# Adaptive layer norm, two attentions and eight experts: the engines' work in slot tables, and the last group of heads by another route

### Which function is being tuned?

```python
mod = (silu(c) @ wmod).reshape(8, 6, 1, -1)
sa, ca, ga, sb, cb, gb = (mod[:, i] for i in range(6))
ga, gb = sign(ga) * maximum(abs(ga), 0.25), sign(gb) * maximum(abs(gb), 0.25)   # sign is +1 at 0
h = layernorm(x) * (1 + ca) + sa
x = x + ga * attention(h, Wq, bq, Wk, bk, Wv, bv, Wo, bo)     # causal, 16 heads of 8
h = layernorm(x) * (1 + cb) + sb                              # f in the kernel
y = h + attention(layernorm(h) * ln1_g + ln1_b, w_qkv, b_qkv, w_o, b_o)     # no mask
h3 = layernorm(y) * ln2_g + ln2_b
ew = softmax over the top 2 of (h3 @ gate_w + gate_b), 0 elsewhere          # 8 experts
moe = sum_e ew[:, e] * (relu(h3 @ W1[e] + b1[e]) @ W2[e] + b2[e])           # 512 hidden
out = x + gb * (y + moe)
```

### What does the change do?

The shared loop of steps is replaced by one table for each engine and layer that says what stands in which slot. The last group's route is new: its sums come from a product of the exponentials with a block of ones, which leaves the sum of each head in all its 32 partitions, and its values are multiplied by the reciprocals of these without being turned. They then meet a second block of output weights, whose rows are laid out in the same padded way, as a second product into the same bank. The final transposes take the other three groups beside zeros in the last one's place. VectorE, not ScalarE, now copies the third group's values and writes yT. The product that gives the gates is cut into four of 128 columns, which stand later in layer 0, and the masks, the gates' work on GpSimd and the splits are put in another order (two splits early, five between the layers, one behind them). The blocks of `keep_clock` in the layers are gone, and between the layers there are 60 in place of 80. The small columns are loaded through ScalarE's queue.

```diff
-CLOCK = (20, 2, 6, 80, 6, 30, 6)
-KEEP = [[0] * HEADS,
-        [0] * HEADS]
-TAIL = [{16: 4, 17: 2, 18: 2, 20: 3, 21: 2}, {16: 3, 17: 4, 18: 4}]
-TAIL_Y, TAIL_WO = (2, 1), (3, 7)
-
-PLACED_AT = {1: 1, 4: 2, 8: 3}
-STACKED_AT = {2: 1, 5: 2, 9: 3}
-SPLIT_AT = {GH * g + GH: g for g in range(GROUPS)}
-SHIFTED_AT = {5: 0, 9: 1, 13: 2, 16: 3}
-SECOND_AT = {**{n + LAG: (n,) for n in range(9)}, 15: (9, 10), 16: (11,), 17: (12, 13), 18: (14, 15)}
-VALUES_AT = {11: ((0, 0),), 12: ((0, 1),), 15: ((1, 0), (1, 1)), 18: ((2, 0), (2, 1)), 19: ((3, 0), (3, 1))}
-Y_OUT_AT = {13: 0, 16: 1, 19: 2, 20: 3}
-Y_TURNED_AT = {14: 0, 17: 1, 20: 2, 21: 3}
-Y_NORMAL_AT = {15: 0, 18: 1, 20: 2, 21: 3}
-STEPS = 22
-
-FILL = 5
-
-GATES_AT = 8
+CLOCK = (20, 2, 6, 60, 6, 30, 6)
+
+PE_SLOTS = (49, 45)
+PE_ROWS = ({0: 0, 2: 1, 3: 2, 5: 3, 6: 4, 7: 5, 9: 6, 10: 7, 13: 8, 16: 9, 19: 10, 21: 11, 25: 12, 27: 13, 30: 14, 33: 15},
+           {0: 0, 2: 1, 3: 2, 5: 3, 6: 4, 7: 5, 9: 6, 10: 7, 14: 8, 16: 9, 18: 10, 20: 11, 22: 12, 27: 13, 29: 14, 32: 15})
+PE_PLACE = ({1: 1, 4: 2, 11: 3},
+            {1: 1, 4: 2, 12: 3})
+PE_SHIFT = ({8: 0, 18: 1, 29: 2, 39: 3},
+            {8: 0, 17: 1, 26: 2, 36: 3})
+PE_COLS = ({12: 0, 14: 1, 17: 2, 20: 3, 22: 4, 24: 5, 26: 6, 28: 7, 32: 8, 34: 9, 36: 10, 38: 11, 43: 12, 44: 13, 46: 14, 47: 15},
+           {11: 0, 13: 1, 15: 2, 19: 3, 21: 4, 23: 5, 25: 6, 28: 7, 31: 8, 33: 9, 35: 10, 37: 11, 39: 12, 40: 13, 42: 14, 43: 15})
+PE_MOD = ({15: 0, 23: 1, 40: 2, 42: 3},
+          {})
+PE_VALUES = ({31: 0, 35: 1, 45: 2},
+             {24: 0, 34: 1, 41: 2})
+PE_TURN = ({37: 0, 41: 1, 48: 2},
+           {30: 0, 38: 1, 44: 2})
+ACT_SLOTS = (32, 31)
+ACT_V_OUT = ({0: 0},
+             {0: 0})
+ACT_STACK = ({1: 0, 2: 1, 3: 2, 6: 3},
+             {1: 0, 2: 1, 3: 2, 7: 3})
+ACT_SPLIT = ({4: 0, 8: 1, 15: 2, 22: 3},
+             {4: 0, 8: 1, 14: 2, 22: 3})
+ACT_SHIFT = ({5: 0, 11: 1, 18: 2, 26: 3},
+             {5: 0, 11: 1, 18: 2, 25: 3})
+ACT_EXPS = ({7: 0, 9: 1, 10: 2, 12: 3, 13: 4, 14: 5, 16: 6, 17: 7, 20: 8, 21: 9, 24: 10, 25: 11, 28: 12, 29: 13, 30: 14, 31: 15},
+            {6: 0, 9: 1, 10: 2, 12: 3, 13: 4, 15: 5, 17: 6, 19: 7, 20: 8, 21: 9, 24: 10, 26: 11, 27: 12, 28: 13, 29: 14, 30: 15})
+ACT_Y_OUT = ({19: 0, 23: 1},
+             {16: 0, 23: 1})
+ACT_MOD = ({27: 0},
+           {})
+DVE_SLOTS = (29, 24)
+DVE_STACK = ({0: 0, 2: 1, 8: 2, 12: 3},
+             {0: 0, 2: 1, 8: 2, 13: 3})
+DVE_MAX = ({1: 0, 3: 1, 4: 2, 5: 3, 6: 4, 7: 5, 9: 6, 10: 7, 11: 8, 13: 9, 14: 10, 15: 11, 16: 12, 17: 13, 18: 14, 19: 15},
+           {1: 0, 3: 1, 4: 2, 5: 3, 6: 4, 7: 5, 9: 6, 10: 7, 11: 8, 12: 9, 14: 10, 15: 11, 16: 12, 17: 13, 18: 14, 19: 15})
+DVE_NORM = ({20: 0, 21: 1, 28: 2},
+            {20: 0, 21: 1, 23: 2})
+DVE_GATES = ({22: 0, 23: 1, 24: 2, 25: 3, 27: 4},
+             {})
+DVE_LAST_Y = ({26: 0},
+              {22: 0})
 
 POOL_MASKED = 3 * GH
 
 GA, SB, CB, GB = range(4)
 
 C_COL, BQ, BK, BV, G1, B1, G2, B2, ONES, NV = 0, 1, 3, 5, 7, 8, 9, 10, 11, 12
-SPLITS_EARLY, SPLITS_IN_L0 = 2, 3
+SPLITS_EARLY, SPLITS_LATE = 2, 1
...
-        w_out = [sb(f"w_out{L}", [P, C]) for L in range(2)]
-        w_out_ga = sb("w_out_ga", [P, C])
+        w_out = [sb(f"w_out{L}", [P, 2, C]) for L in range(2)]
+        w_out_ga = sb("w_out_ga", [P, 2, C])
+        all_ones = sb("all_ones", [P, 32])
...
             sp.dma_start(x_in[:, :, :], x_v).then_inc(x_landed, 16)
-            sp.dma_start(cols[:, :], io["cols"]).then_inc(cols_in, 16)
...
-            pool.tensor_tensor(expert_rows[:, :, :], ident[0:2 * E, 0:E][:, :, None].to_broadcast([2 * E, E, P]),
-                               ident[0:2 * E, E:2 * E][:, :, None].to_broadcast([2 * E, E, P]), ALU.add).then_inc(consts, 1)
-            pool.iota(iota_e[:, :], pattern=[[1, E]], base=0, channel_multiplier=0,
-                      allow_small_or_imprecise_dtypes=True).then_inc(consts, 1)
+            pool.memset(all_ones[:, :], 1.0).then_inc(y_cleared, 1)
+            for L in range(2):
+                pool.memset(y_norm[L][:, :, HEADS - GH:HEADS, :], 0.0).then_inc(y_cleared, 1)
...
+            act.dma_start(cols[:, :], io["cols"]).then_inc(cols_in, 16)
...
             def attention(L):
                 hT_out(L)
                 highs_out(L)
-                k_stack_out(L, 0)
-                for n in range(STEPS):
-                    if n == 0:
+                for slot in range(ACT_SLOTS[L]):
...
+                    elif slot in ACT_STACK[L]:
+                        k_stack_out(L, ACT_STACK[L][slot])
...
+                    elif slot in ACT_MOD[L]:
+                        mod_out()
...
+            def last_y_out(L):
+
+                g = GROUPS - 2
+                done = L * (GROUPS - 1) + g
+                dve.wait_ge(av_full, L * GROUPS + g + 1)
+                dve.wait_ge(y_full, done - 1)
+                dve.tensor_copy(y_sb[done % 2][:, :], values_bank(g)[:, 0:T]).then_inc(y_sb_done, 1)
...
+            def yT_out(L):
+
+                dve.wait_ge(y2T_full, L + 1)
+                dve.tensor_scalar(yT[L][:, :], turn_bank[:, 0:T], cols[:, BV + L:BV + L + 1], None, ALU.add).then_inc(yT_done, 1)
...
+                dve.wait_ge(sums_full, L + 1)
+                dve.reciprocal(last_inv[:, :], k_bank[:, 0:T]).then_inc(last_inv_done, 1)
+                yT_out(L)
+                dve.wait_ge(last_inv_done, L + 1)
+                dve.wait_ge(av_full, L * GROUPS + GROUPS)
+                dve.tensor_tensor(last_yT[L][:, :], av_bank[:, 0:T], last_inv[:, :], ALU.mult).then_inc(last_yT_done, 1)
...
+            def over_keys(ps, L, n, values):
+
+                c = n % GH
+                p = probs[:, n % RING, :, :].rearrange("p t q -> p (t q)")
+                for t in range(NT):
                     if L == 0 and t == 1:
-                        ins = pe.matmul(ps[:, P:T], v_pad[L][:, t, n, :], p[:, T:T + P], start=False, stop=True,
+                        ins = pe.matmul(ps[32 * c:32 * (c + 1), P:T], values[t], p[:, T:T + P], start=False, stop=True,
                                         tile_position=(0, 32 * c), skip_group_check=True)
                     else:
-                        ins = pe.matmul(ps, v_pad[L][:, t, n, :], p[:, T * t:T * (t + 1)], start=(t == 0), stop=(t == 1),
+                        ins = pe.matmul(ps[32 * c:32 * (c + 1), 0:T], values[t], p[:, T * t:T * (t + 1)], start=(t == 0), stop=(t == 1),
                                         tile_position=(0, 32 * c), skip_group_check=True)
-                if t == NT - 1:
-                    ins.then_inc(av_full, 1)
+                return ins
...
+            def last_sums(L):
+
+                pe.wait_ge(y_cleared, 1)
+                if L == 0:
+                    pe.wait_ge(mod_done, 1)
+                pe.wait_ge(k_stacked, L * GROUPS + GROUPS)
+                pe.wait_ge(cols_free, L * HEADS + HEADS)
+                for n in range(HEADS - GH, HEADS):
+                    ins = over_keys(k_bank, L, n, [all_ones[:, :]] * NT)
+                ins.then_inc(sums_full, 1)
+
+            def last_values(L):
+
+                pe.wait_ge(y_sb_done, L * (GROUPS - 1) + GROUPS - 2)
+                for n in range(HEADS - GH, HEADS):
+                    ins = over_keys(av_bank, L, n, [v_pad[L][:, t, n, :] for t in range(NT)])
+                ins.then_inc(av_full, 1)
...
+            def modulation(m):
+
+                if m == 0:
+                    pe.wait_ge(silu_done, 2)
+                    pe.wait_ge(wmod_in[1], 16)
+                    pe.wait_ge(k_stacked, GROUPS)
+                ins = pe.matmul(k_bank[:, C * m:C * (m + 1)], silu_bc[:, :], wmod[:, C * (2 + m):C * (3 + m)], start=True, stop=True)
+                if m == 3:
+                    ins.then_inc(mod_full, 1)
...
-                for n in range(STEPS):
-                    if n in TAIL[L]:
-
-                        pe.wait_ge(k_stacked, L * GROUPS + GROUPS)
-                        keep_clock(TAIL[L][n], k_bank)
-                    if n < HEADS:
-                        scores_rows(L, n)
-                    if n in PLACED_AT:
-                        place_parts(L, PLACED_AT[n])
-                    for h in SECOND_AT.get(n, ()):
-                        if L == 0 and h == 0:
-                            pe.wait_ge(mod_done, 1)
-                        scores_cols(L, h)
-                    if n in SHIFTED_AT:
-                        shift_queries(L, SHIFTED_AT[n])
-                    for g, t in VALUES_AT.get(n, ()):
-                        weighted_values(L, g, t)
-                    if n in Y_TURNED_AT:
-                        y_transposes(L, Y_TURNED_AT[n])
-
-                keep_clock(TAIL_Y[L], k_bank)
+                for slot in range(PE_SLOTS[L]):
+                    if slot in PE_ROWS[L]:
+                        scores_rows(L, PE_ROWS[L][slot])
...
+                last_sums(L)
                 pe.wait_ge(shift_done, L * GROUPS + GROUPS)
-                pe.wait_ge(y_done, L * GROUPS + GROUPS)
```

(160 more changed lines are left out.)

26 lines of the change are left out of this document (12 added, 14 removed).

### Where does the old version spend its time?

One profiled execution on the slowest core, in us unless ns is written; L12 is line 12 of the kernel. 1 busy time (PEld: TensorE's weight loads), 2 busy tenths in 40 slices (PEclk: granted clock), 3 DMA queues, 4 the chain that ended last, 5 costly groups with the idle time before them and its releaser, 6 DMA issues.

```text
span 140.9 us, 1987 instructions; the slowest of 8 cores (136.0 to 140.9 us)
## 1 busy us (share of the span) xinstructions
PE 126.6 (90%) x691; PEld 87.8 (62%) x691; DVE 62.3 (44%) x179; ACT 56.3 (40%) x133; POOL 57.7 (41%) x68
## 2 busy tenths in 40 slices
PE   6399999999999988778989999999757999999993
PEld 1376676846665644355866566454326899999882
DVE  6525644353400025646643434010254596776671
ACT  4443422433414311033144436244201968777720
POOL 7490997224449002399999910000041000232240
PEclk9999955555555569998555555555896999999999
DMA  3779532200000400003000000000000000000001
GB/s 63 186 139 332 221 143 66 93 2 0 0 0 0 156 0 0 2 0 120 29 0 0 5 0 0 0 0 0 5 0 0 0 0 2 5 0 0 0 2 37
DMA packets 3050, 5.67 MB, mean 40 GB/s; under 512 B 592, under 2 KB 1888, under 8 KB 3040
## 3 DMA queue, kind: packets, MB, share of 16 engines
q1 hardware_dynamic: 2896, 5.48, 12.8%
q10 hardware_dynamic: 144, 0.07, 0.2%
HBM read 5.41 MB, written 0.13 MB: 39 GB/s over the span
## 4 chain that ended last, share of the span: by engine, by line
PE 49%; issue 20%; POOL 17%; DVE 6%; DMA 3%; ACT 3%; POOLq 1%; SPq 0%; DVEq 0%; ACTq 0%
POOL W_low L304 8%; PE bank L999 7%; POOL W_high L301 7%; PE bank L1042 6%; PE bank L853 4%; PE bank L875 3%; PE bank L891 3%; PE bank L921 3%; PE bank L852 3%; DMA cols<-in_cols 3%; PE bank L816 2%; PE bank L772 2%; PE bank L854 2%; POOL rstd L296 2%; PE bank L934 1%
## 5 line engine op out<-in xcount | busy, mean ns | idle before, releaser
L447 ACT ACTIVATE probs<-bank 128x384 f32<-128x384 f32 (+1 forms) x32 | 16.8, 544 | 24.1 <-PE bank L892 13.8
L304 POOL TENSOR_TENSOR W_low<-W,W_high 128x1024 fp32r<-128x1024 f32 x8 | 18.8, 2350 | 0.6
L772 PE MATMUL bank<-warm 128*128 128x512 bf16 (+3 forms) x53 | 16.8, 426 | 1.1 <-DVE warm L534 1.1
L296 POOL TENSOR_TENSOR rstd<-var_eps,minus_half 128x2 f32<-128x2 f32 x4 | 2.8, 708 | 34.4 <-DVE var_eps L545 34.4
L301 POOL TENSOR_TENSOR W_high<-W,one 128x1024 fp32r<-128x1024 f32 x8 | 15.1, 1893 | 3.7 <-DMA W<-in_experts 3.7
L624 DVE TENSOR_REDUCE peak<-bank 128x2 f32<-128x512 f32 x16 | 10.8, 691 | 13.2 <-PE bank L857 13.0
L503 ACT ACTIVATE probs<-bank,cols 128x256 f32<-128x256 f32 x32 | 13.3, 467 | 5.6 <-PE bank L999 5.6
L715 DVE TENSOR_TENSOR k_stack<-probs,q_stack 128x512 fp32r<-128x512 f32 x16 | 11.7, 736 | 5.7 <-ACT q_stack L510 5.4
L630 DVE RECIPROCAL y_inv<-bank 128x8 f32<-128x8 f32 x8 | 1.6, 206 | 23.6 <-PE bank L934 23.6
L921 PE MATMUL bank<-probs,v_pad 128*32 128x256 f32 x96 | 12.1, 634 | 0.0
L621 DVE TENSOR_REDUCE peak<-bank 128x1 f32<-128x128 f32 x16 | 4.7, 292 | 14.8 <-PE bank L854 14.8
(11 more groups left out here) (184 smaller groups left out, 289.6 us busy)
## 6 DMA issues: line engine op xcount, KB each, us to landing
W<-in_experts SPq DMA_DIRECT2D x8, 512.0 KB, 5.9
wmod<-in_L_wmod SPq DMA_DIRECT2D x1, 256.0 KB, 4.3
w_in<-in_w_in SPq DMA_DIRECT2D x1, 192.0 KB, 3.7
w_in<-in_L_ffn_w_qkv SPq DMA_DIRECT2D x1, 192.0 KB, 6.5
rows_bc<-in_rows SPq DMA_DIRECT2D x1, 132.0 KB, 5.1
x_in<-in_x SPq DMA_DIRECT2D x1, 128.0 KB, 2.3
wmod<-in_L_wmod SPq DMA_DIRECT2D x1, 128.0 KB, 3.5
w_out<-in_L_attn_Wo SPq DMA_DIRECT2D x1, 64.0 KB, 4.0
```

Of the source, the lines that this page charges most:

```text
L304: pool.tensor_tensor(W_parts[1][:, e, :], W[:, e % W_RING, :], W_parts[0][:, e, :], ALU.subtract).then_inc(w_low, 1)
L447: act.activation(p[:, 0:width], col_bank[n % 2][:, 0:width], ACT.Exp, scale=SCALE).then_inc(cols_free, 1)
L772: pe.matmul(ps[:, 0:P * m], warm[:, :], warm[:, None, :].to_broadcast([P, m, P]), start=True, stop=True)
```

### How fast was the old version?

| what | value |
| --- | --- |
| time, median of 3 runs | 142.56 us (142.37 to 142.6) |
| profiled execution, its time and its span | 142.65 us and 140.9 us |
| spans of the 8 cores | 136.0 to 140.9 us |
| mean granted clock, slowest and quickest core | 0.745 and 0.787 |
| TensorE (PE) busy | 126.6 us, 90% of the span |
| VectorE (DVE), ScalarE (ACT), GpSimd (POOL) busy | 62.3, 56.3, 57.7 us |

### Did it help?

Change in run time: +6.4%.

The kernel after takes 151.47 us (151.07 to 152.0, 4 runs), beside 142.47 us of the kernel before in the same comparison: a ratio of 1.0643, 95% interval 1.0582 to 1.0705, so 9.0 us slower where 3.2 us faster were forecast. A few single runs on both sides, with one die slower than the other, are not in the ratios.

What follows compares the result with a forecast made beforehand. The prediction took the attention layers to be bound by TensorE at 1.2 GHz, so only gaps could close: 142.6 - 1.8 (layer 0) - 1.0 (layer 1) - 0.4 (start) = 139.4 us, with 136.4 to 142.2 us held 8 times in 10.

Steps and rivals of the forecast that it cites:

- I count zero: Layer 0: the gate product moves from a fast stretch into a slow one, other work moves forward; counted as zero.
- the expert splits stay off the path: Around the layers: GpSimd's reordered expert splits were claimed not to lie on the critical path; no time counted.
- those 3.2 us: Whole kernel: the forecast saving, from 1.8 us in layer 0, 1.0 us in layer 1 and 0.4 us at the start.
- The net in layer 0: Layer 0: 4.0 us of fillers, transposes and waits go, 2.2 us of sums and products are added; 1.8 us saved.
- that term: Layer 1: 0.6 us net from removed and added work, plus 0.4 us a better order may close; 1.0 us saved.
- The step that sets the sums' reciprocal and product at 0.45 us: End of layer 0: the product with the reciprocals, ahead of the second output product, was counted as 0.45 us added.
- The start: Kernel start: columns leave on ScalarE's queue, so their landing and everything behind on the first queue come some 0.4 us earlier.
- The strongest way to slower: Layer ends: without fillers the higher clock returns later behind each layer or drops sooner ahead of layer 1; 143.6 us.
- Its other half: Ahead of layer 1: with the fillers gone, the higher clock drops sooner; part of the slower case of 143.6 us.
- The 20 fewer blocks between the layers: Between the layers: removed fillers run in time that waits for VectorE and GpSimd anyway; no time counted.

### Why was the prediction wrong?

The forecast was 139.4 us, within 136.4 to 142.2; measured were 151.5 us. The loss has two causes, and both were steps that the prediction set to zero.

**The main cause is the gate product's move out of its place ahead of the first scores.** The prediction said that it went from a fast stretch to a slow one while other work moved forward, "I count zero". Two things were missed. The product stood where TensorE otherwise waits for ScalarE's copy of the keys: without it TensorE idles 0.61 us there on every core, and the granted clock falls from the level of 2.4 GHz to that of 1.2 GHz at 12 to 18 us in place of 16 to 23. The higher level had lasted 6.8 to 10.2 us before this fall and now lasts 3.4 to 6.8 us, and one core does not reach it ahead of layer 0 at all. The layer runs on at the lower level, so layer 0 grew from 40.3 to 45.7 us. And the four pieces take 2.3 us of TensorE's time at the lower level, where the one product took 0.86 us. With GpSimd's order put right, the product put back in front, and its copy on ScalarE behind the keys' copy, the kernel takes 142.64 us; without the product put back it takes 147.57. That is 4.9 us. The reverse agrees: the kernel before with this move and what hangs on it (the gates' copy later, GpSimd's masks ahead of its work on the gates) takes 147.59 us, 5.0 more. That it is the empty place and not only where the pieces run is shown by 0.64 us of useless products in the gap, with the pieces left late: 3.0 us came back, of the 5.1 that GpSimd's order (below) does not explain. How the clock weighs such a gap stays open. With the product in front but its copy ahead of the keys' copy, the gap is 1.1 us and stands behind the product; the clock then fell later (15 to 20 us) than with the 0.61 us, and layer 0 took 42 us.

**The second cause is GpSimd's order behind layer 1.** The prediction said that the expert splits stay off the path. They do as work, but the constants for the experts and the last split were put right behind GpSimd's third reciprocal root, when VectorE normalizes behind layer 1. Its two instructions took 1.95 us each, beside 0.77 us in the kernel before and 0.34 us in the normalization ahead of layer 1. TensorE waited 4.5 us (2.2 before), and the low clock at the experts' start lasted 6.8 to 10.2 us in place of 3.4. With GpSimd's instructions ahead of that root the kernel takes 147.57 us, 3.9 less. Of these, 2.3 us are the normalization. The experts' 1.8 us go with a shorter low clock, but that the hold alone lengthens it is not shown. With the hold still there and the product back in front, four cores had 3.4 us of low clock; with the hold gone and the product in front, five had 6.8 us. The Trainium skill, "SBUF — State Buffer", section "Who interferes with whom", says that VectorE in its modes with two ports and GpSimd share a pair of ports which whoever comes first holds for its whole instruction. By that rule the trace agrees: VectorE's 1.95 us are about the length of GpSimd's 1.88 and 1.92 us, and the instructions go down to 0.77 us beside GpSimd's products of 0.72 us.

4.9 and 3.9 us are 8.8 of the 9.0 us. So the rest of the change, from which the prediction took its 3.2 us, gives nothing in the time: with both causes undone, 142.64 us beside 142.57, ratio 1.0012 (0.9966 to 1.0058).

**Where those 3.2 us went.** Count each group of matmuls by how far it moves TensorE's end on, on one core of each kernel whose clock fell at about the same time (18.0 us before, 17.3 us with both causes undone). In layer 0 the blocks of zeros gave 2.0 us and not 3.17: one that is recorded with 0.42 us moves TensorE's end on by only 0.21 us, as it overlaps the one ahead of it. The last group's transposes gave 0.4 us as forecast, and idle time 0.9 us. The sums by ones cost 1.5 us (forecast 1.4) and the second output product 0.45 us (forecast 0.35). What was not in the sum: the scores by columns cost 1.0 us more in either layer. The first matmul of a head's scores by columns moves the end on by 0.51 us behind most other work, but by only 0.06 to 0.13 us on average behind scores by rows, which it overlaps in the trace. In layer 1 four of sixteen stood behind other work before and seven do in the new slots. The scores by rows get 0.2 us of that back in layer 0 and 0.7 us in layer 1. The net in layer 0 is 0.3 us (41.9 to 41.6 us), beside 1.8 forecast.

In layer 1 the blocks of zeros gave 1.7 us and not 2.53, idle time 1.1 us, placing the parts and shifting the queries 1.2 us, and the transposes 0.3 us. The sums cost 2.0 us (forecast 1.8) and the output products 0.6 us. The net is 1.4 us (39.4 to 38.0 us; 1.2 us in the medians of all cores), beside 1.0 forecast: the total of that term held, with other parts in it. Between the layers 0.8 us of it is lost again on five of the eight cores. The 142.64 us are the slowest core's; the spans of the profiled cores are 138.2 us in the median beside 138.7 before.

**The reciprocal.** The step that sets the sums' reciprocal and product at 0.45 us sized it by an ordinary instruction: the reciprocal of 128x256 takes 1.76 us. It runs beside the last values' product, and only 0.2 us of waiting for yT show, so this cost little.

**The start.** The small columns on ScalarE's queue were to bring everything 0.4 us forward. The first scores begin at 11.7 us in the median beside 12.4 before, and at 12.0 us with the product put back, so 0.3 to 0.6 us came. The missing product has little part in that: moved alone in the kernel before, it left them at 12.3 us. No run moved the columns' load alone.

**The strongest way to slower** that was named had the right force and the wrong place and size. It looked at the ends of the layers and gave 143.6 us; the clock fell some 4 to 6 us sooner inside layer 0, for the work taken away at its head. Its other half, a clock that drops sooner ahead of layer 1, came true in small: on three of the eight cores after, the clock is low for 3.4 us there, and from the normalization to the first scores it takes 5.2 us beside 4.3 on the others. With both causes undone this shows on five cores, in the kernel before on none. The 20 fewer blocks between the layers, which the prediction took as free, are the likely reason; no run put them back alone.

### What carries over to other kernels?

Where TensorE has two clock levels and its work is the limit, ask of each product that is moved what TensorE does in the place it leaves: a product taken out of a wait of 0.6 us ahead of a long dense stretch cost nearly 5 us here, and the place of one copy on ScalarE 3.5 us. Work without a dependency is worth most in a wait, at the head of such a stretch. And before a term is read off a profile, ask how far an instruction moves the engine's end on, which for overlapping matmuls can be half of its recorded time (0.21 us of 0.42). At an instruction of VectorE on the critical path, look at what GpSimd starts at that moment, even if GpSimd is far off the path.

### What did the runs show that was not expected?

- How much layer 0 owes to the clock: 29.6 us where it never fell (core 2 of the run with blocks of zeros in the gap, whose whole span was 130.8 us), 38 to 45 us where it fell at 16 to 23 us, 44 to 47 us where it fell at 12 to 15 us. One core of the run with both moves undone but the copy not yet behind the keys' copy took 126.1 us in all. The slowest core sets the time, so such cores gain nothing.
- Where the profile shows a clock of 1.00, it may hold no record at all. Core 6 of the kernel after is shown at 1.00 through layer 0:

```profile
11.50:57.80 46.30, 45.03 (x221) 29.65 (x220) 16.69 (x50) 13.28 (x31) 15.31 (x20) 1.00 0.16 58
```

  It took 47.4 us for the layer, as long as the cores at 0.50, and its chain of waits shows 0.40 us for a matmul of the scores by rows that takes 0.25 us at the higher level. Its first record of the clock is the rise at 56.5 us; on the other cores the first is a rise at 8.7 to 11.4 us, and matmuls ahead of that rise take 0.56 us in place of 0.36 although 1.00 is shown. So this core ran layer 0 at the lower level from its first scores on. The Trainium skill, "TensorE: Matmul & The Clock Gate", section "Seeing it yourself", warns that such events have been unreliable on trn2. The trace agrees in that the share shown cannot be taken alone; durations of one kind of matmul are the check.
- A reciprocal of VectorE on 128x256 takes 1.76 us, one on 128x8 0.21 us, and a product of 128x256 0.42 us.
